# Mix's weights split in pairs four states ahead, and its first sequence prepared in the tower's last pass

## What was changed

The staging of single units becomes a staging of pairs (B and C of one state; u and z; the small dt unit apart) in five places: S, the old two slots; X, in `xdt2`; A, B and C, in the arena where B rows of the tower lie. State n splits the pair of state n+3, as two wide operations on each engine. For the first sequence, the layer norm of its tokens, their transposes, the combined output weights, the high parts and the first pairs move into states 0 to 14 of the tower's last pass. Its softplus moves from GpSimd to VectorE, chunk by chunk, and the last pass's gate and output projection stand among the first sequence's own operations. The clipping of FFN's weights moves from the last states behind Mix's last gate.

```diff
+        pair_slots = ["X", "S", "A", "B"] + ["CS"[q % 2] for q in range(4, N_PAIRS - 1)] + ["S"]
...
 SyncE, after the weights' sums
-            for k in range(N_UNITS):
-                if k < 2:
-                    sp.wait_ge(s("w_summed"), N_UNITS - 1 + k)
-                else:
-                    sp.wait_ge(s("w_low"), k - 1)
-                stage_unit(N_UNITS + k)
+            sp.wait_ge(s("w_summed"), N_PIECES)
+            stage_pair(1)
+            for q, rows in ((2, 3), (3, 6), (4, NS)):
+                sp.wait_ge(s("dbu_done"), NS * (ITS - 1) + rows)
+                stage_pair(q)
+            sp.wait_ge(s("w_low"), 3)
+            stage_pair(5)
+            for q in range(6, N_PAIRS):
+                sp.wait_ge(s("w_low"), q if q < N_PAIRS - 1 else q + 1)
+                stage_pair(q)
...
 GpSimd
-            pool.wait_ge(s("h_added"), ITS + 2)
+            pool.drain()
...
-            for n in range(9, 14):
-                softplus_rest(0, n)
-            delta_u_product(0)
             for c in range(NC):
+                pool.wait_ge(s("m_delta_ready"), c + 1)
+                last = g.tensor_tensor(xdt_m[:, c, :], delta_m[:, 0, c, :], y_m[:, 0, c, :], ALU.mult)
+                if c == NC - 1:
+                    last.then_inc(s("m_xdt_ready"), 1)
+                pool.drain()
                 dbu_product(0, c)
...
 ScalarE, in state n of the tower's last pass
+                if n in (5, 6):
+                    spread_tokens(0, (2 * n - 10, 2 * n - 9))
+                if n == 8:
+                    dt_high()
+                if n == 9:
+                    for a in range(2):
+                        copy_x(0, a, 5 + a)
+                if n == 10:
+                    x_high(0)
+                if n == 11:
+                    output_weights()
+                if n in (12, 13):
+                    high_parts(n - 12)
+                if n == 14:
+                    normal_tokens(0)
...
 ScalarE, in state n of Mix's sequence b
-                if b == 0 and n + 2 < NS:
-                    for k in (7 + 2 * n, 8 + 2 * n):
-                        high_parts(k)
+                if b == 0 and n == 0:
+                    act.wait_ge(s("out_done"), 2 * ITS)
+                if b == 0 and n + 4 < N_PAIRS:
+                    high_parts(n + 4)
...
 VectorE, in state n of the tower's last pass
+                if n == 0:
+                    deviations(0, range(0, 2 * TT))
+                if n == 2:
+                    mean_squares(0, first)
+                if n == 4:
+                    shifts(0, first)
...
-                        if n in (9, 10, 11):
-                            low_parts(n - 9)
...
+            def low_parts(q):
+
+                dve.wait_ge(s("w_high"), q + 2)
+                v.scalar_tensor_tensor(pair_part(q, 1), pair_stage(q, 0), winv[:, 0:1], pair_part(q, 0), ALU.mult, ALU.subtract)
+                low = pair_part(q, 2, 64)
+                v.scalar_tensor_tensor(low, pair_stage(q, 1, 64), winv[64:P, 1:2], low, ALU.mult, ALU.subtract).then_inc(s("w_low"), 1)
...
 VectorE, behind state n of Mix's sequence b
-                if b == 0 and n + 2 < NS:
-                    for k in (7 + 2 * n, 8 + 2 * n):
-                        low_parts(k)
-                if b == SEQS - 1 and n == 13:
-                    dve.wait_ge(s("f_wmean"), 1)
...
+                if b == 0 and n == 0:
+                    low_parts(3)
+                if b == 0 and n + 4 < N_PAIRS:
+                    low_parts(n + 4)
+                if b == 0 and n == 4:
+                    deviations(1, range(2 * TT, SEQS * TT))
...
+            def softplus_first(c):
+
+                dve.wait_ge(s("m_logs"), c + 1)
+                d = delta_m[:, 0, c, :]
+                v.scalar_tensor_tensor(m_l_first[c], m_u[:, c, :], 1.0, m_l_first[c], ALU.subtract, ALU.subtract).then_inc(s("m_part"), 1)
+                dve.drain()
+                v.tensor_tensor(m_u[:, c, :], m_e[:, c, :], m_l_first[c], ALU.subtract).then_inc(s("m_lost"), 1)
+                dve.drain()
+                v.tensor_tensor(d, d, m_u[:, c, :], ALU.add).then_inc(s("m_summed"), 1)
+                dve.drain()
+                v.tensor_scalar(d, d, 0.0001, 1.0, ALU.max, ALU.min).then_inc(s("m_delta_ready"), 1)
...
             x_low(0)
-            both_parts(5)
-            softplus_part(0, range(NC))
-            for c in range(NC):
-                taps_mix(0, c, U_BANKS[c])
-            clip_delta(0)
-            mean_squares(1, others)
-            both_parts(6)
-            shifts(1, others)
+            dt_low()
+            low_parts(0)
+            gate(ITS - 1)
+            taps_first(0)
+            low_parts(1)
+            taps_first(1)
+            softplus_first(0)
+            softplus_first(1)
+            taps_first(2)
+            softplus_first(2)
+            low_parts(2)
             for half in range(2):
-                add_residual(0, half, (2, 4)[half])
+                add_half(ITS - 1, half, OUT_BANKS[half])
+            for half in range(2):
+                add_residual(0, half, RES_BANKS[half])
...
             add_tail(UNITS - 1)
-            gate(SEQS - 1)
+            gate_mix(SEQS - 1)
+            ffn_weights()
...
 TensorE, between the tower and the first state
-            for a in range(2):
-                turn_x(0, a, 2 + a)
-            dth_proj(0, 1)
+            dth_proj(0, 5)
+            pe.wait_ge(s("w_low"), 2)
+            pe.wait_ge(scan_done, NC * NS * ITS)
+            u_proj(0, 0, U_BANKS[0])
             pe.wait_ge(s("m_dth_copied"), 1)
+            pe.wait_ge(s("c_used"), NS * ITS)
             for c in range(NC):
                 delta_proj_mix(0, c, DTP_BANKS[c])
...
+            u_proj(0, 1, U_BANKS[1])
+            pe.wait_ge(s("gated"), ITS)
+            u_proj(0, 2, U_BANKS[2])
...
+            b_rows(0, 0)
+            b_rows(0, 1)
             for half in range(2):
-                residual(0, half, (2, 4)[half])
-            pe.wait_ge(s("m_res_added"), 2)
+                out_half(ITS - 1, half, OUT_BANKS[half])
+            b_rows(0, 2)
+            for half in range(2):
+                residual(0, half, RES_BANKS[half])
```

More of the change, by code:

```diff
@@ L108, in build_program, with dt_part, pair_part @@
         assert tok_end <= ARENA, tok_end
[L111 to L122, removed]
+        N_PIECES = 3 + 2 * NS
+        N_PAIRS = 1 + NS
+        PIECE, PAIR_WORDS = NC * P, 3 * NC * P
+        SMALL_WORDS = 3 * P // 2 + PAIR_WORDS
+        assert 3 * P // 2 + N_PAIRS * PAIR_WORDS <= ARENA
+        def dt_part(i, p0=0):
+            return arena[p0:P, i * P // 2:(i + 1) * P // 2].bitcast(f16)
+        def pair_part(q, i, p0=0):
+            first = 3 * P // 2 + q * PAIR_WORDS + i * PIECE
+            return arena[p0:P, first:first + PIECE].bitcast(f16).rearrange("p (u o) -> p u o", u=2)
         def tile_part(tile, i, m):
             if tile == 2 * NC:
-                k, j = 0, 0
-            elif tile < 2 * NC:
-                k, j = (2, tile) if tile < NC else (1, tile - NC)
+                return dt_part(i)[:, 0:m]
+            if tile < 2 * NC:
+                q, u, j = (0, 1, tile) if tile < NC else (0, 0, tile - NC)
             else:
                 j, n = divmod(tile - MIX_TILES, NS)
[L132 to L136, removed]
+                q, u, j = (1 + n, 0, j) if j < NC else (1 + n, 1, j - NC)
+            return pair_part(q, i)[:, u, j * P:j * P + m]
         at[0] = SMALL_WORDS
@@ L276, in decay_bank, with pair_stage, pair_loaded @@
             return DECAY_BANK[(n + c) % 2]
[L278 to L284, removed]
+        WORDS = 2 * PIECE
+        stage_slots = {"S": wstage[:, :, :, :],
+                       "X": xdt2[:, 1, :, :].rearrange("p c t -> p (c t)").rearrange("p (u i o) -> p u i o", u=2, i=2)}
+        for slot, first in (("A", tok_end - NS * T), ("B", tok_end - NS * T + 2 * WORDS), ("C", tok_end - 2 * WORDS)):
+            stage_slots[slot] = arena[:, first:first + 2 * WORDS].rearrange("p (u i o) -> p u i o", u=2, i=2)
+        pair_slots = ["X", "S", "A", "B"] + ["CS"[q % 2] for q in range(4, N_PAIRS - 1)] + ["S"]
+        N_SMALL = 5
+        dt_stage = b_sb[:, 2, 0:2 * P].rearrange("p (i o) -> p i o", i=2)
+        def pair_stage(q, i, p0=0):
+            return stage_slots[pair_slots[q]][p0:P, :, i, :]
+        def pair_loaded(q):
+            if q < 4:
+                return (("small_loaded", 16 * N_SMALL), ("staged_S", 16), ("staged_AB", 16 * 2), ("staged_AB", 16 * 2))[q]
+            return "staged_" + pair_slots[q], 16 * pair_slots[:q + 1].count(pair_slots[q])
         assert used[0] <= 208 * 1024 - 1024, used[0]
@@ L683, in weights_between, with dt_high @@
-            def weights_between(it, n):
-                if it < ITS - 1 and n in (0, 1, 5, 12, 13):
-                    sum_unit(5 * it + (0, 1, 5, 12, 13).index(n))
-                if it == ITS - 1 and n == 6:
+            def dt_high():
+                act.wait_ge(s("small_loaded"), 16 * N_SMALL)
```

(202 more changed lines are left out.)

203 lines of the change are left out of this document (87 added, 116 removed).

## The program it belongs to

```python
h = tok_ref(x)                      # 2 layers x 4 sequences = 8 passes of the "tower"
h = h + attn_ref(layernorm(h))      # "Mix"
h = h + ffn_ref(layernorm(h))       # "FFN"

def attn_ref(x):                    # D = 384 channels, N = 16 states
    xn = layernorm(x) * ln_w + ln_b
    p = xn @ W_in.T
    z, u, dth = p[..., :D], p[..., D:2*D], p[..., 2*D:2*D+R]
    Bpar, Cpar = ...                # each (B, L, D, N): most of W_in's rows
    u = causal_conv(u, conv_w) + conv_b
    dt = clip(softplus(dth @ W_dt + dt_bias), 0.0001, 1.0)
    dA, dBu = exp(dt[..., None] * A), (dt * u)[..., None] * Bpar
    # scan over time: h = dA * h + dBu ; y = sum over n of C * h
    g = (y + u * Dskip) * silu(z)
    return (rms(g) * norm_w + x @ W_res.T) @ W_out.T

def weight_quant(w):                # FFN
    scale = 1.0 / max(mean(abs(w)), 1e-5)
    return clip(round(w * scale), -1, 1) / scale
```

## Baseline

| | |
|---|---|
| time, median of 3 runs | 1648.04 us (1646.55 to 1648.46) |
| profiled execution, its own time | 1647.95 us |
| its span in the profile | 1645.9 us |
| VectorE (DVE) busy | 1328.5 us, 81% |
| TensorE (PE) busy | 1246.4 us, 76% |
| GpSimd (POOL) busy | 1159.2 us, 70% |
| ScalarE (ACT) busy | 1002.0 us, 61% |
| last product of the tower's last pass | at 836.34 us |
| Mix's first scan and last scan | at 898.95 us, up to 1530 us |
| TensorE's mean granted clock, 898.9 to 1120 us; 1120 to 1250 us | 0.82; 0.99 |

### Profiler output for the unedited kernel

The page is one execution under the profiler, slowest core; times in us unless marked ns, Lnnn a source line. Parts: engine busy times, 40 slices in busy tenths (PEclk is TensorE's granted clock), DMA queues, the critical chain, the costliest instruction groups (busy, mean ns, idle before and its releaser), DMA issues. The chain is left out here.

```text
span 1645.9 us, 14678 instructions
## 1 busy us (share of the span) xinstructions
PE 1246.4 (76%) x4109; PEld 569.0 (35%) x4136; DVE 1328.5 (81%) x1450; ACT 1002.0 (61%) x1742; POOL 1159.2 (70%) x626
## 2 busy tenths in 40 slices
PE   4686877878687886877557675669998999898464
PEld 2333323333232433323233222234444534443323
DVE  2888888898888988888975766689788788888567
ACT  5775776767667685665436554546676566556174
POOL 5879697887969879698624443458679669888141
PEclk9889899998989989899886878789999999899577
DMA  4321110222102121111000121210000000010001
GB/s 100 114 87 64 61 71 19 88 84 82 59 27 88 53 88 64 62 51 36 29 20 20 58 58 39 58 39 1 1 1 1 1 1 0 1 29 1 9 0 38
DMA packets 22987, 70.08 MB, mean 43 GB/s; under 512 B 4568, under 2 KB 8480, under 8 KB 18720
## 3 DMA queue, kind: packets, MB, share of 16 engines
q1 hardware_dynamic: 22144, 67.64, 12.3%
q0 software_dynamic: 768, 1.57, 0.6%
HBM read 67.37 MB, written 1.84 MB: 42 GB/s over the span
## 5 line engine op out<-in xcount | busy, mean ns | idle before, releaser
L482 POOL TENSOR_TENSOR dbu<-xdt,decay 128x512 f32<-128x512 f32 x192 | 244.0, 1280 | 185.3 <-ACT decay L908 184.7
L656 ACT ACTIVATE ps<-delta,tok_par 128x512 f32<-128x512 f32 x384 | 257.3, 685 | 143.6 <-DVE decay L1129 89.6
L443 POOL TENSOR_TENSOR dbu<-xdt,arena 128x1536 f32<-128x1536 f32 x85 | 300.9, 3540 | 0.2 <-issue 0.2
L1620 PE MATMUL ps<-arena,ident 128*128 128x512 f32 x512 | 272.9, 659 | 14.8 <-DVE arena L1134 14.8
L908 ACT ACTIVATE decay<-ps,rmax 128x512 f32<-128x512 f32 x192 | 131.1, 684 | 173.1 <-PE ps L1737 168.6
L1351 DVE TENSOR_TENSOR_SCAN hs<-ps,dbu 128x512 f32<-128x512 f32 x192 | 228.2, 1211 | 9.6 <-ACT ps L900 7.2
L900 ACT ACTIVATE ps<-delta,mix_par 128x512 f32<-128x512 f32 x192 | 131.7, 686 | 57.9 <-DVE hs L1351 57.0
L1129 DVE TENSOR_TENSOR_SCAN hs<-ps,dbu 128x512 f32<-128x512 f32 x129 | 148.9, 1205 | 13.0 <-ACT ps L656 12.4
L1733 PE MATMUL ps<-b_sb,arena 128*128 128x512 f16 (+1 forms) x206 | 88.0, 427 | 93.4 <-DVE arena L1197 67.3
L1129 DVE TENSOR_TENSOR_SCAN decay<-ps,dbu 128x512 f32<-128x512 f32 x129 | 149.1, 1205 | 11.7 <-ACT ps L656 9.9
L1620 PEld LDWEIGHTS ps<-arena,ident 128*128 128x128 f32 x512 | 105.0, 209 | 125.0 <-issue 115.8
(11 more groups left out here) (283 smaller groups left out, 2880.8 us busy)
## 6 DMA issues: line engine op xcount, KB each, us to landing
arena<-b_scratch SPq DMA_DIRECT2D x32, 1024.0 KB, 4.8
wstage<-in_mix_units SPq DMA_DIRECT2D x70, 384.0 KB, 3.1
out<-h SPq DMA_DIRECT2D x4, 384.0 KB, 2.6
arena<-in_L_tok_in_proj_w SPq DMA_DIRECT2D x2, 576.0 KB, 6.0
arena<-in_ffn_in SPq DMA_DIRECT2D x1, 768.0 KB, 5.4
arena<-in_L_tok_out_proj_w SPq DMA_DIRECT2D x2, 288.0 KB, 3.9
arena<-in_tok_xp SPq DMA_DIRECT2D x2, 192.0 KB
arena<-in_ffn_out SPq DMA_DIRECT2D x1, 384.0 KB, 5.8
```

The source lines that it names most:

```text
L443: g.tensor_tensor(dbu_slot(i), xdt_t, row.to_broadcast([P, NC, T]), ALU.mult).then_inc(s("dbu_done"), 1)
L482: g.tensor_tensor(dbu[:, u % 2, c, :], xdt_m[:, c, :], b_m[:, c, :], ALU.mult).then_inc(s("m_dbu_done"), 1)
L656: A(bank(decay_bank(n, c)), delta2[:, it % 2, c, :], ACT.Exp, scale=A_tok[:, it // SEQS, c, n:n + 1]).then_inc(s("decay_ready"), 1)
L1620: last = mm(bank(c), ident[:, :], prod[:, n % 2, c, :], start=False, stop=n == NS - 1)
```

## Expected

The prediction took a round trip per state through two staging slots, not a full engine, to bound Mix's first sequence. Savings of 46 + 25 + 4 + 7 = 82 us take 1648 to 1566 us, between 1545 and 1592.

## Timing with the edit

Run time went down by 4.1%.

The kernel takes 1579.21 us (1578.13 to 1580.05), against 1647.3 us before on the same chip: a ratio of 0.9586 (95% interval 0.957 to 0.9603), 68.1 us less. The profiled execution's span is 1577.3 us, 68.6 us shorter than before.

The account below looks back on a forecast made before the run.

Parts of the forecast that it names:

- four states ahead: Mix's first sequence: splitting weight pairs this far ahead takes out the per-state round trip through two staging slots.
- 46 us of the 82 from the first sequence: Mix's first sequence: 221.1 us falls to about 173, saving about 48, counted as 46 because GpSimd lengthens some VectorE operations.
- takes the round trip out: Mix's first sequence: earlier splits end TensorE's 67.3 us wait for remainders, which themselves wait 26.6 us for ScalarE's high parts.
- The 94%: Mix's first sequence: VectorE's 163 us of work at some 94% busy, as after this stretch, gives about 173 us.
- The rival: First sequence, from a follow-up: remainders' own VectorE work sets the pace, time stays 1573 to 1582 us; no chance given.
- The transition: Tower's last product to first scan: 62 us becomes some 37, VectorE about 26, TensorE about 31 beside it; saves about 25.
- The last pass: Tower's last pass: some 11 us of remainders leave, statistics and waits for ScalarE come in; saves about 4 us.
- The end: Clipping of FFN's weights stops holding up scans and falls into an 11.51 us wait for TensorE; saves about 7 us.
- The way to a slower kernel: Last-pass decays stall on ScalarE beyond the transition's gain, staging waits keep first sequence at 221 us: near 1655, slower 0.03.

## Review

### Why the prediction was right in direction and range, and 13 us too low

**What caused the gain.** Two parts of some 29 us each and a smaller one. Before TensorE can use Mix's f32 weights, ScalarE makes f16 high parts of them and VectorE f16 remainders; the two together are called a split. The first sequence of Mix fell from 224.67 to 195.71 us because a state's weights are split one state further ahead: TensorE's wait for the remainders went from 67.3 to 5.2 us, and with that one state of lead taken back, all else kept, the sequence took 244.92 us and the kernel 1626.62 instead of 1579.21. (The lead is now three states, as the section on the change has it; "four states ahead" counts pairs, and the first pair, u and z, belongs to no state.) The stretch between the tower and Mix's first scan fell from 62.61 to 34.19 us; with the preparation of the first sequence's tokens put back behind the tower it took 52.1 us and the kernel 1591.66, so 17.9 of the 28.4 us come from that move, and the other 10.5 were not taken apart. The clipping of FFN's weights, put back into the last states, cost 11.3 us.

**The step that failed.** I had forecast 1566 us, with 46 us of the 82 from the first sequence; 29.0 came. The failing step was that splitting further ahead "takes the round trip out", so that VectorE would run at some 94% and the sequence would take about 173 us. One round trip went, that of TensorE with the remainders. The other stayed: ScalarE makes a pair's high parts near the end of a state, and VectorE waits for them in that same state, before its next scan, 30.2 us in 11 waits, though TensorE uses the pair only two states later. VectorE was busy 81% of the sequence. With ScalarE's high parts moved one state earlier and nothing else changed, that wait fell to 0.3 us, VectorE was busy 96%, the sequence took 174.29 us and the kernel 1559.35. The amount of VectorE's work had been sized well enough, 163 us against 158.09 measured; the order in which two engines meet was not looked at. Here the lead protected only TensorE, the consumer that it was counted from.

The 94% had no ground in the trace either. It was said to be VectorE's share "as after this stretch", but there, in the kernel before, TensorE is busy 95% and VectorE 84% (window; PE, PEld, DVE, ACT, POOL busy; granted clock, DMA, GB/s):

```profile
1120.00:1250.00 130.00, 123.30 (x577) 59.33 (x576) 109.25 (x122) 87.47 (x138) 100.97 (x67) 0.99 0.00 1
```

That VectorE reached 96% once the wait was gone bears the figure out afterwards, and that is luck.

**The rival.** Had the splits' own work been the limit, moving the high parts would have changed nothing. It gave 19.9 us. The work is not free: with eleven of the splits cut to 16 of 768 columns the kernel took 1552.18 us, 27.0 us less, about half of it through the same wait, which fell from 30.2 to 15.1 us. The two edits were not tried together, and the gain of each contains part of the other's.

**The transition** was foreseen at 25 us and gave 28.4: the new stretch is 34.19 us, against the 37 foreseen. The number came out better than its terms. Foreseen were about 26 us of VectorE's operations and 11 us of waits beside them; measured, VectorE was busy 31.09 us (1.2 of them the tower's last product) and stood for about 3. The operations were put too low and the waits too high, and that the two errors nearly cancel is luck. TensorE's projections, foreseen at 31 us, took 26.10.

**The last pass** was foreseen to save 4 us and saved 2.7: the remainders left it, and statistics and token work came in. With that work moved out again, the tower ended 4.1 us earlier.

**The end** was foreseen at 7 us; the last sequence and what follows saved 10.0. The clipping left the scans' way, where its two pairs of operations took 4.75 and 3.61 us, and TensorE's work behind the last gate got shorter, which had not been foreseen: its second half of the output projection, 2.22 us now, took 4.16 us with the clipping back.

**The way to a slower kernel** (decays of the last pass held up on ScalarE, and waits for staging places in the first sequence) did not come: no staging load shows among ScalarE's waits in the first sequence, and the tower's last pass got shorter.

### What to carry to other kernels

When work is moved ahead of its use, check every pair of engines that hand it over, not only the last one. If producer and consumer of an intermediate stand in the same step of both programs, and the producer comes to it late in the step, the consumer stands until then, although the end result is needed only steps later. Put each stage of such a chain one step ahead of the next; here that was an edit of a few lines on one engine and worth 19.9 us. And before a wait is counted as saved, ask what the waiting engine will wait for next.

### What was not expected of the hardware

One pair of operations, the scaling and upper clipping of FFN's weights on VectorE, took 4.75 us among the scans, where GpSimd was busy for 4.34 of those 4.75 us, and 1.81 us behind them, where GpSimd did nothing. The remainders' 64-row operation took 1.02, 1.93 or about 3.0 us at the same shape. GpSimd's timeline after, beside the first long one:

```profile
875.85 1.26 POOL L508 TENSOR_TENSOR dbu<-xdt,decay 128x512 f32<-128x512 f32 x1 [0.53 <-ACT decay L959]
877.08 3.05 POOL L517 TENSOR_TENSOR zs<-zs,decay 128x1024 f32<-128x1024 f32 x1
```

VectorE's timeline after in the same stretch:

```profile
876.20 1.73 DVE L1277 SCALAR_TENSOR_TENSOR arena<-arena,winv 128x768 f16<-128x768 f32 x1
877.94 3.00 DVE L1279 SCALAR_TENSOR_TENSOR arena<-arena,winv 64x768 f16<-64x768 f32 x1
880.98 1.02 DVE L1277 SCALAR_TENSOR_TENSOR arena<-arena,winv 128x768 f16<-128x768 f32 x1
882.01 1.02 DVE L1279 SCALAR_TENSOR_TENSOR arena<-arena,winv 64x768 f16<-64x768 f32 x1
```

The operation begun at 877.94 ends at 880.94, 0.81 us behind the end of GpSimd's at 880.13, and the one begun at 876.20 ends 0.82 us behind the end of GpSimd's at 877.11; the next ones, with GpSimd idle, take 1.02 us. The run with eleven splits cut to 16 of 768 columns says it more plainly. VectorE's timeline there:

```profile
914.28 1.51 DVE L1279 SCALAR_TENSOR_TENSOR arena<-wstage,winv,arena 128x16 f16<-128x16 f32 x1 [0.69 <-ACT arena L713]
915.81 1.21 DVE L1281 SCALAR_TENSOR_TENSOR arena<-wstage,winv,arena 64x16 f16<-64x16 f32 x1
...
951.42 0.23 DVE L1279 SCALAR_TENSOR_TENSOR arena<-arena,winv 128x16 f16<-128x16 f32 x1 [3.45 <-ACT arena L713]
```

GpSimd's timeline in the same run:

```profile
913.40 2.35 POOL L517 TENSOR_TENSOR zs<-zs,tokbuf 128x1024 f32<-128x1024 f32 x1
915.72 1.26 POOL L508 TENSOR_TENSOR dbu<-xdt,decay 128x512 f32<-128x512 f32 x1
```

The operations of 1.51 and 1.21 us each end 0.04 us behind one of these, and the one with GpSimd idle takes 0.23 us. At both widths the end follows GpSimd's by some 0.2 us less than the operation takes alone. That is a wait and then a run, not a slower run. The Trainium skill says under "SBUF — State Buffer", section "Who interferes with whom", that a VectorE instruction with two SBUF inputs contends with a GpSimd instruction that reads SBUF, and that the port pair they share is an exclusive lock; the trace agrees for the remainders, which have two such inputs.

A 64-row operation took as long as a 128-row one of the same 768 columns, 1.02 us each.

TensorE's granted clock was lower after a longer wait. After a wait of 4.49 us at 930 to 935 us, 13 matmuls took 5.15 us at a granted clock of 0.50 (the lower level, 1.2 GHz), where 11 before the wait took 2.16 us at 1.00 (2.4 GHz). The second half of Mix's last output projection took 2.22 us at 1.00 and, with the clipping back in the last states, 4.16 us at 0.52. What set the clock in the latter pair was not tested.
